# Second products of all eight experts in two-part form, a new order of the steps, and the last group's weights spread by TensorE

### Which function is being tuned?

```python
h = patches(x) @ tok_W.T + tok_b                       # 64 x 92 x 128
z = layernorm(h)
q, k, v = split(z @ w_qkv.T)                           # 8 heads of 64
attn = softmax(q @ k.T / 8)
attn = einsum('bhij,hg->bgij', attn, reattn_w)         # heads mixed
attn = layernorm_over_heads(attn) * ln_g + ln_b
h = h + (attn @ v) @ w_out.T + b_out
z = layernorm(h)
scores = softmax(z @ gate_w.T)
combine = top-2 of scores, scaled to sum 1             # tokens x 8
h1 = relu(einsum('th,ehf->tef', z, w1) + b1)
eo = einsum('tef,efh->teh', h1, w2) + b2
y = einsum('te,teh->th', combine, eo)
return h + y + relu(z @ sw1 + sb1) @ sw2 + sb2
```

### Which lines change?

- UNITS has four entries, so all eight experts' second products are in high and low parts and three float32r products each; the shared expert alone stays one float32 product. This adds the splits H2 and H3 to each iteration that has them.
- STEPS, ORDER_0 and ORDERS_END are new orders, the iteration G = 1 has an order of its own, ORDER_1, and BANKS is new. These lists are left out below except for the last two iterations.
- STILL puts 4, 9, 11 and 4 products without a use ahead of four attention steps of G = 0 and G = 1.
- In the iteration before the last, the T steps make the first products of the last group for all eight experts, and ScalarE keeps relu of them in spread. In the last iteration TensorE spreads the routing weights (S0 to S7: a product with a constant matrix, shares) and VectorE multiplies; the store to DRAM and the loads from it fall away for that group alone.
- The step shift adds the bias to hT_old on GpSimd, and OP is emptied by one VectorE instruction in place of four.

```diff
-UNITS = ("H0", "H1",)
+SHARES = tuple(f"S{e}" for e in range(E))
+PLACES = 5
+UNITS = ("H0", "H1", "H2", "H3",)
 NBANK = 3
-BANKS = [['Z0', 'Z8', 'OP', 'TH2', 'TX2', 'V2', 'Y4', 'Y0', 'V0'],
- ['Z1', 'Z6', 'Z7', 'TK', 'TH', 'TX', 'CT', 'BS', 'Y5', 'Y2', 'Y3'],
- ['Z2', 'Z3', 'Z5', 'Z4', 'V3', 'RT', 'YF', 'Y1', 'Y7', 'Y6']]
+BANKS = [['Z1', 'Z7', 'Z5', 'Z4', 'TK', 'TH', 'TX', 'Y5', 'Y3', 'Y4', 'BS'],
+ ['Z6', 'Z3', 'OP', 'TH2', 'TX2', 'V3', 'YF', 'Y6', 'Y0', 'V0'],
+ ['Z0', 'Z2', 'Z8', 'RT', 'V2', 'CT', 'Y7', 'Y1', 'Y2']]
...
-FILL_BUSY = {}
+STILL = {(0, ("dots", 2)): (4, "Y0"), (0, ("mix", 2)): (9, "Y0"), (1, ("dots", 1)): (11, "OP"), (1, ("av", 1)): (4, "OP")}
...
-    if step in WIDE:
+    if step in WIDE + SHARES:
         return True
...
- [('mix', 0), ('sq', 0), ('av', 0), ('ev', 0), 'Z0', ('rstd', 0), ('scale', 0), 'Z5', 'Z1', 'Z8', ('av', 1),
-  ('ev', 1), 'Z4', 'Z6', 'OP', 'Z2', 'TH2', 'Z7', 'NH2', 'Z3', 'TX2', 'RT', 'R2', 'R3', 'YF', 'CT', 'hold'],
- ['Z8', 'Z3', 'T6', 'Z0', 'Z1', 'T5', 'T2', 'T7', 'T4', 'YF']]
...
+ [('mix', 0), 'Z0', 'Z4', ('av', 0), ('sq', 0), ('ev', 0), 'Z6', ('rstd', 0), ('scale', 0), 'Z7', 'Z8', 'Z3',
+  ('av', 1), ('ev', 1), 'Z2', 'Z5', 'OP', 'TH2', 'Z1', 'NH2', 'TX2', 'RT', 'T0', 'T1', 'R2', 'T2', 'T3', 'T4', 'T5',
+  'T6', 'T7', 'R3', 'YF', 'hold', 'CT'],
+ ['Z8', 'S0', 'S1', 'S2', 'S3', 'S4', 'S5', 'S6', 'S7', 'YF']]
...
+    if isinstance(G, int) and G == 1:
+        return ORDER_1
...
         def wide(step):
 
-            n = [other for other in order(LAST - 1) if other in WIDE].index(step)
-            return [ps_dots[:, 0, :], ps_dots[:, 1, :], ps_mix[:, 0, :], ps_mix[:, 1, :], ps_av[:, :]][n], n + 1
+            steps = order(LAST - 2) + order(LAST - 1)
+            n = [other for other in steps if other in WIDE + SHARES].index(step)
+            places = [ps_dots[:, 0, :], ps_dots[:, 1, :], ps_mix[:, 0, :], ps_mix[:, 1, :], ps_av[:, :]]
+            return places[n % PLACES], n + 1
 
         def bank(step):
             return ps_fill[BANK[step]]
@@ -542,7 +564,7 @@
                 if step == "XO" and exists(G + 2, NG):
                     sp.wait_ge(patch_low, 2 * (G + 2))
                     load(G + 2)
-                if step == "CT":
+                if step == "CT" and exists(G + LAG[step] + 1, NG):
                     g = G + LAG[step]
                     sp.wait_ge(weights_flat, g + 1)
                     sp.dma_start(weights_dram, flat[:, :]).then_inc(weights_stored, 16)
@@ -614,6 +636,14 @@
                         last = pe.matmul(ps[:, 0:128], qkv[:, 8 + k, :], woTb[:, k, :], start=(k == 0), stop=(k == 3))
                     last.then_inc(filled[BANK["pM"]], 1)
 
+            def still_products(step, G):
+
+                count, free = STILL[G, step]
+                wait_free(pe, free, G)
+                columns = act1_split[0][:, 0:4, :].rearrange("p e w -> p (e w)")
+                for _ in range(count):
+                    pe.matmul(bank(free)[:, 0:W], columns[:, 0:128], columns[:, 0:W], start=True, stop=True)
+
             def attention(kind, b, s):
                 if kind == "dots":
 
@@ -655,6 +685,8 @@
 
             def do(step, G):
                 keep_busy(step, G)
+                if (G, step) in STILL:
+                    still_products(step, G)
                 if isinstance(step, tuple):
                     kind, s = step
                     G_of[0] = G
@@ -672,7 +704,19 @@
                         pe.wait_ge(exp_ready, B)
                         pe.wait_ge(aT_ready, B)
                         pe.wait_ge(oT_ready, B)
+                        wait_emptied(pe, "TX2", G)
+                    at_least(pe, wide_emptied, n - PLACES)
                     products(to[:, 0:W], [w[:, int(step[1]), :] for w in w1_split], [m[:, 0:W] for m in x2T])\
+                        .then_inc(wide_filled, 1)
+                    return
+                if step in SHARES:
+                    to, n = wide(step)
+                    if n == E + 1:
+                        pe.wait_ge(shares_ready, 1)
+                        wait_emptied(pe, "CT", G - 1)
+                    pe.wait_ge(wide_emptied, min(n - PLACES, E))
+                    at_least(pe, wide_scaled, n - PLACES - E)
+                    pe.matmul(to[:, 0:W], shares[:, int(step[1]), :], combT[:, :], start=True, stop=True)\
                         .then_inc(wide_filled, 1)
                     return
                 g = G + LAG[step]
@@ -693,11 +737,6 @@
                     if isinstance(G, int):
                         pe.wait_ge(split_ready, len(RAW_SPLITS))
                     pe.wait_ge(oT_ready, SLOTS * g + SLOTS)
-                if FILL_BUSY.get(step, 0) and 0 <= g and G < LAST - 2:
-                    wait_free(pe, step, G)
-                    columns = w1_split[0][:, 0:4, :].rearrange("p e w -> p (e w)")
-                    for _ in range(FILL_BUSY[step]):
-                        pe.matmul(bank(step)[:, 0:W], columns[:, 0:128], columns[:, 0:W], start=True, stop=True)
                 if step == "CT":
                     pe.wait_ge(route, N_ROUTE * (g + 1))
                 if step == "RT" and isinstance(G, int):
@@ -759,10 +798,10 @@
                 elif step == "YF":
                     pe.matmul(ps[:, 0:W], b2_all[:, :], combT[:, :], start=True, stop=False)
                     if direct(G):
-                        experts = [other for other in order(G) if other in EXPERTS + WIDE + (f"Z{E}",)]
+                        experts = [other for other in order(G) if other in EXPERTS + SHARES + (f"Z{E}",)]
                         for other in experts:
-                            if other in WIDE:
-                                pe.wait_ge(wide_emptied, wide(other)[1])
+                            if other in SHARES:
+                                pe.wait_ge(wide_scaled, wide(other)[1] - E)
                             else:
                                 wait_emptied(pe, other, G)
                             e = int(other[1])
@@ -852,6 +891,13 @@
                         attention_rstd(b)
                     return
                 if step in WIDE:
+                    e = int(step[1])
+                    ps, n = wide(step)
+                    wait_emptied(act, f"Z{e}", G)
+                    act.wait_ge(wide_filled, n)
+                    act.activation(spread[:, e, :], ps[:, 0:W], ACT.Relu, bias=vecT[:, e:e + 1]).then_inc(wide_emptied, 1)
+                    return
+                if step in SHARES:
                     return
                 g = G + LAG[step]
                 if step == "R2":
@@ -888,7 +934,8 @@
                     act.activation(x2T[0][:, 0:W], ps[:, 0:W], ACT.Copy).then_inc(high_ready[1], 1)
                 elif step == "CT":
                     wait_filled(act, step, G)
-                    act.activation(flat[:, :], ps[0:E, 0:W], ACT.Copy).then_inc(weights_flat, 1)
+                    if exists(g + 1, NG):
+                        act.activation(flat[:, :], ps[0:E, 0:W], ACT.Copy).then_inc(weights_flat, 1)
                     act.activation(combT[0:ROWS_CT, :], ps[0:ROWS_CT, 0:W], ACT.Copy).then_inc(high_ready[2], 1)
                 elif step in ("Y0", "Y2", "Y4", "Y6"):
                     empty(step, G, yT[:, :, :, int(step[1]), :], chunked(ps))
@@ -1117,12 +1164,14 @@
                 if step in NO_FILL:
                     return
                 if step in WIDE:
+                    return
+                if step in SHARES:
                     e = int(step[1])
                     ps, n = wide(step)
-                    dve.wait_ge(weights_spread[e // 2], 16 * NG)
+                    dve.wait_ge(wide_emptied, wide(f"T{e}")[1])
                     dve.wait_ge(wide_filled, n)
-                    dve.scalar_tensor_tensor(out=act1[:, e, :], in0=ps[:, 0:W], scalar=b1_neg[:, e:e + 1],
-                                             in1=spread[:, e, :], op0=ALU.max, op1=ALU.mult).then_inc(wide_emptied, 1)
+                    dve.scalar_tensor_tensor(out=act1[:, e, :], in0=spread[:, e, :], scalar=b1_neg[:, e:e + 1],
+                                             in1=ps[:, 0:W], op0=ALU.add, op1=ALU.mult).then_inc(wide_scaled, 1)
                     return
                 g = G + LAG[step]
                 ps = bank(step)
@@ -1134,11 +1183,8 @@
                     at_least(dve, held, g)
                     at_least(dve, shifted, G)
                     wait_filled(dve, step, G)
-                    for s in range(SLOTS):
-                        last = dve.scalar_tensor_tensor(out=h2T[:, s, :], in0=ps[:, N * s:N * s + N],
-                                                        scalar=bias_old[:, s:s + 1], in1=hT_old[:, s, :],
-                                                        op0=ALU.add, op1=ALU.add)
-                    last.then_inc(emptied[BANK[step]], 1)
+                    dve.tensor_tensor(h2T[:, :, :], ps[:, 0:W].rearrange("p (s n) -> p s n", n=N), hT_old[:, :, :],
```

(39 more changed lines are left out.)

### What did one profiled run look like?

The page is one execution under the profiler, slowest core; times in us unless marked ns, Lnnn a source line. Parts: engine busy times, 40 slices in busy tenths (PEclk is TensorE's granted clock), DMA queues, the critical chain, the costliest instruction groups (busy, mean ns, idle before and its releaser), DMA issues.

```text
span 632.2 us, 17001 instructions
## 1 busy us (share of the span) xinstructions
PE 604.8 (96%) x6275; PEld 527.6 (83%) x6275; DVE 435.9 (69%) x1322; ACT 406.5 (64%) x1346; POOL 369.5 (58%) x545
## 2 busy tenths in 40 slices
PE   8887889999999999999999999999999999998895
PEld 7767789898989989898989888898988888887773
DVE  4453647778677777778777767777687767776543
ACT  3476657686867767676867667676857767676110
POOL 2754538585766748575756748575756747546100
PEclk9987869999999999999999999999999999999897
DMA  6000030120303030120302030120303020201112
GB/s 233 25 3 26 1 98 26 38 98 10 126 2 109 27 110 26 49 87 14 121 2 111 25 111 25 59 78 14 123 2 121 16 109 3 85 25 42 70 30 91
DMA packets 15459, 37.43 MB, mean 59 GB/s; under 512 B 1808, under 2 KB 4240, under 8 KB 15376
## 3 DMA queue, kind: packets, MB, share of 16 engines
q1 hardware_dynamic: 15376, 36.34, 16.9%
HBM read 33.13 MB, written 3.20 MB: 57 GB/s over the span
## 4 chain that ended last, share of the span: by engine, by line
PE 89%; DVE 3%; ACT 2%; POOL 2%; DMA 2%; issue 1%; SPq 0%; DVEq 0%; POOLq 0%; ACTq 0%
PE ps_fill L413 16%; PE ps_fill L414 14%; PE ps_fill L415 13%; PE ps_mix L641 12%; PE ps_dots L629 11%; PE ps_fill L777 7%; PE ps_av L649 7%; PE ps_fill L569 5%; PE ps_fill L769 2%; PE ps_fill L751 1%; DMA spread<-weights 1%; PE ps_fill L752 1%; PE ps_fill L741 1%; POOL sum L1226 1%; ACT sq L810 1%
## 5 line engine op out<-in xcount | busy, mean ns | idle before, releaser
L802 ACT ACTIVATE ex<-ps_dots,negmax 128x92 f32<-128x92 f32 x384 | 123.9, 334 | 31.3 <-DVE negmax L1069 31.2
L1226 POOL TENSOR_TENSOR sum<-sq 92x384 f32<-92x384 f32 x64 | 64.1, 1002 | 73.7 <-ACT sq L810 73.6
L1220 POOL TENSOR_TENSOR probs<-ex,rinv 128x552 f32<-128x552 f32 x64 | 71.1, 1112 | 57.9 <-DVE rinv L1075 57.9
L1166 DVE SCALAR_TENSOR_TENSOR act<-ps_fill,b_neg,spread 128x368 f32<-128x368 f32 x123 | 68.3, 594 | 28.4 <-PE ps_fill L415 21.7
L641 PEld LDWEIGHTS ps_mix<-mixk,probs 64*92 64x92 f32 x1536 | 69.5, 161 | 18.2 <-issue 10.6
L641 PE MATMUL ps_mix<-mixk,probs 64*92 64x64 f32 x1536 | 78.3, 250 | 3.1 <-DVE aT L1085 2.7
L629 PE MATMUL ps_dots<-xT,yT 128*64 128x92 f32 x1536 | 76.8, 250 | 4.0 <-ACT ex L802 4.0
L629 PEld LDWEIGHTS ps_dots<-xT,yT 128*64 128x64 f32 x1536 | 65.0, 139 | 15.5 <-ACT ex L802 8.3
L802 ACT ACTIVATION_READ_ACCUMULATOR ex<-ps_dots,negmax 128x1 f32 x384 | 77.7, 202 | 0.0
L1085 DVE TENSOR_TENSOR aT<-ps_mix,arstd 92x384 f32<-92x384 f32 x128 | 64.3, 542 | 7.2 <-ACT arstd L820 7.2
L810 ACT ACTIVATE sq<-ps_mix 92x768 f32<-92x768 f32 x64 | 51.6, 806 | 13.2 <-PE ps_mix L641 12.2
(11 more groups left out here) (190 smaller groups left out, 1524.0 us busy)
## 6 DMA issues: line engine op xcount, KB each, us to landing
spread<-weights SPq DMA_DIRECT2D x64, 368.0 KB, 5.3
xin<-in_x SPq DMA_DIRECT2D x16, 372.0 KB, 3.0
out<-fT SPq DMA_DIRECT2D x16, 184.0 KB, 1.9
act<-w_raw SPq DMA_DIRECT2D x1, 576.0 KB, 6.5
w_sb<-w_raw SPq DMA_DIRECT2D x1, 576.0 KB, 7.2
qkv<-qk_raw SPq DMA_DIRECT2D x1, 512.0 KB, 5.1
spread<-tok_raw SPq DMA_DIRECT2D x1, 256.0 KB, 3.8
spread<-wv_raw SPq DMA_DIRECT2D x1, 256.0 KB, 5.3
```

The lines of the kernel that those rows point to most:

```text
L802: last = act.activation(ex[:, s % 2, c, :], ps_dots[:, c // HALF, o:o + N], ACT.Exp, bias=negmax[:, c:c + 1], accum_out=sums[:, s % 2, c:c ...
L1166: dve.scalar_tensor_tensor(out=act1[:, e, :], in0=ps[:, 0:W], scalar=b1_neg[:, e:e + 1], in1=spread[:, e, :], op0=ALU.max, op1=ALU.mult).t ...
L1220: pool.tensor_tensor(probs[:, s % 2, :, :], ex[:, s % 2, :, :], rinv[:, s % 2, :].unsqueeze(2).broadcast_to([128, CHUNKS, N]), ALU.mult).t ...
L1226: pool.tensor_tensor(sum4[:, :, :, :], sq[:, :, 0:4, :], sq[:, :, 4:8, :], ALU.add)\
```

### How fast was the old version?

| what | us |
|---|---|
| time before, median of 3 runs (lowest to highest) | 630.79 (629.08 to 631.88) |
| the profiled execution's own time | 634.0 |
| its span in the profile | 632.2 |
| PE busy in the span | 604.8 (96%) |
| PEld, weight loads | 527.6 (83%) |
| DVE busy | 435.9 (69%) |
| ACT busy | 406.5 (64%) |
| POOL busy | 369.5 (58%) |
| PE's share of the chain that ended last | 89% |
| mean granted TensorE clock | 0.973 of full speed |
| a split of two experts on GpSimd (L489), mean of one | 1.777 |

### Faster or slower?

Run time went down by 1.7%.

| | kernel before | changed kernel |
|---|---|---|
| median, us | 631.34 (629.08 to 632.14) | 620.31 (619.66 to 620.66) |
| profiled span, us | 632.2 | 618.8 |
| PE busy, us | 604.8 (96%) | 598.6 (97%) |
| ACT busy, us | 406.5 | 433.6 |
| POOL busy, us | 369.5 | 421.4 |

The ratio is 0.983, with a 95% interval of 0.9802 to 0.9858: 1.7% faster, 11.0 us. In a later comparison on one chip, with 13 runs of the kernel before (median 631.99, 627.44 to 635.7), the changed kernel took 620.16 (619.66 to 620.78) and the ratio was 0.9801 (0.9761 to 0.984). The execution of the kernel before that was profiled took 634.0 us, 2.7 more than its median.

A forecast was written before the change was run, and what follows sets the result against it. The prediction took TensorE to bound the kernel, busy throughout the steady stretch. From 630.8 us it took 6 for the steady part, 4 for the start and 6 for the end: 615 us, 605 to 626 in 8 of 10 cases.

The forecast's parts named there:

- Its three mechanisms: Cheaper second products in the steady part, 6 us; idle times filled at the start, 4; loads removed at the end, 6.
- TensorE bounds the steady part: Steady iterations: TensorE is busy for all 37.00 us between 300 and 337 us at full clock, so its work counts.
- waits of TensorE behind these splits: Steady iterations, strongest opposing case: GpSimd splits of 1.8 us leave TensorE waiting, then at half clock; 42 us lost, 657 us.
- The steady part, 6 us: 14 iterations: four experts change to three float32r products each, saving 0.11 us apiece, 6 us less.
- The start, 4 us: Start: 28 added products fill TensorE's idle times and the second group's own order shortens them; 4 us less.
- The end, 6 us: End: weight loads, 5.15 us, and second products, 8.22 us, give way to multiplications, 4.9 us; net 6 us less.
- A second term: End: 18 matmul instructions of 8.22 us, part of it at half clock, leave the chain.
- The term against it: End: all eight first products, 4.1 us, stand ahead of the routing's transpose and delay it by that much.

### Why was the prediction right in its direction and too large in two of its terms?

The forecast was 615 us, 605 to 626; measured were 620.3, 11.0 us less than before where 16 were expected. Its three mechanisms were found on the chip, the end at half of its price and the steady part at three quarters.

**The main cause.** No single part carries the gain; three parts do, in three stages. With only four experts in split form the changed kernel took 624.86 us in place of 620.2, so the other four are worth 4.6 us. The new end alone on the kernel before took 629.0 in place of 631.99, 3.0 us (0.9 to 5.1). Of the 11.8 us that lie between 631.99 and 620.16 in one comparison, 4.2 are then left, about 2 to 6 by that interval, for the start and for what the parts do only together. Taking from the changed kernel's start either the added products (623.95 us) or the second group's own order (623.99 us) made it 3.7 and 3.8 us slower. Those two overlap: one keeps the clock over waits at 36 to 60 us, the other removes a wait at 75 to 79 us. Their sum isn't their joint worth, which was not run by itself. The profiled executions add up in the same way: counted to the same point of an iteration, the start is 4.3 us shorter, of which 0.7 are two more iterations with all experts split, so 3.6 for the start; the last iteration but one is 1.2 us shorter in the changed kernel (32.01 to 30.76) and not with the new end alone (31.9).

**TensorE bounds the steady part.** Right. The iteration went from 35.39 to 35.06 us, and back to 35.42 with four experts split and all new orders kept. The added splits on GpSimd, from 24.1 to 27.8 us busy of 37, cost no more than the tenth of a microsecond below. The forecast named waits of TensorE behind these splits, which would have given 657 us; they did not come: over 12 iterations TensorE was busy for all 420.77 us.

**The steady part, 6 us.** Mis-sized: 14 x 0.33 = 4.6 us. The price of the products themselves was right: three float32r products of 0.17 us for one float32 product of 0.62 us, and the second products of an iteration went from 5.11 to 4.66 us, 0.45 less where 0.44 was forecast. But the iteration shrank only by 0.33 us. The step that failed is taking the saving of a block as the saving of the iteration: about 0.1 us of it is lost again in the products behind the block, with no wait of TensorE in the trace, and what slows them stays open. The Trainium skill, FP8 and Floating Point Precision, TensorE Precision Notes, says that true float32 takes four passes through the array. The trace agrees: 368 columns four times at 2.4 GHz are 0.613 us by this estimate, and the profile shows 0.62.

**The start, 4 us.** The mechanism was right: the stretches from 60 to 65 and from 85 to 90 us, where the granted clock was 0.50, are at 1.00. The size came out near, with 4.2 us as the rest and 3.7 or 3.8 us for either half of it, but the forecast had no sum behind its 4 us, so that is in part luck. Without the added products TensorE was busy 1.30 us of the 5 us from 55 to 60, and from 60 to 65 us the granted clock was 0.50. By the Trainium skill, TensorE: Matmul & The Clock Gate, section "What's actually happening", the slow clock is the default state and activity releases it; these rows agree.

**The end, 6 us.** Mis-sized: with the new end alone on the kernel before the time fell by 3.0 us (0.9 to 5.1); the tail, from the last routing's first step on VectorE to the last emptying of a bank, fell from 24.3 to 19.9 us in two single executions, that of the kernel before being 2.7 us above its median. The forecast took away 5.15 us of loads and 8.22 us of second products and put 4.9 us of multiplications and 4.1 us of first products in their place. That is 4.4 us and not 6; only with the store to DRAM, 1.60 us, which it doesn't name, is it 6.0.

The step that failed is that the second products were put behind the eight multiplications as if they cost nothing beside their 4.9 us. TensorE, which works in order, issues all eight spreading products first, and the last three wait for a bank to be emptied by a multiplication (they start at 608.61, 609.12 and 609.63 us), so that the second products began 2.3 us after the first multiplication and then took 5.6: from 607.87 to 615.8 us, 7.9 us and not 4.9.

A second term is uncertain. The 8.22 us of 18 second-product instructions were in part at half clock; at full clock they take 5.6. In the one profiled execution of the kernel before this came behind a wait of 3.92 us. With the route through DRAM put back on the changed kernel, the waits were 1.48, 2.37 and 0.89 us, the clock stayed at full speed, and the kernel was 2.1 us slower; but there a first product shares a PSUM bank with the routing weights, and waiting for it breaks up the long wait. How often the kernel before has the half clock in its end no trace shows; over all executions on one chip the median of its mean granted clock was 0.976, and 0.984 with the new end alone.

The term against it was near: the first products placed ahead of the transpose (T0 to T7) delayed it from 6.1 us after the last routing's first step (605.00 to 611.11) to 9.9 (595.51 to 605.36), by 3.7 us with 4.1 forecast.

### What carries over to other kernels?

Where one engine is busy throughout, price the instruction form by the distance between starts: a float32 product of 368 columns cost as much here as 3.7 float32r products, so that three with split operands pay if the splits fit into other engines' free time; allow for some of the gain to be lost around them (a quarter of it here, with no wait that shows). At a tail, write down the order in which the in-order engine issues, and what each piece needs, before calling a piece hidden. Price a half-clock stretch together with the wait ahead of it: here the wait was broken up where two steps shared a bank, and the half clock was gone. And don't undo one stage's order while banks of another plan stay: here that built an 11 us loss out of a part worth 2 to 3 us.

### What did the runs show of the hardware?

- A change between the two forms of product shows no cost of its own. From the start of two float32 instructions (one product of 368 columns) at 320.36 us to the start of the second float32r product behind them at 321.15 are 0.79 us, which is 0.62 + 0.17; with ten float32 instructions ahead it is 325.97 - 322.71 = 3.26 us, 3.09 + 0.17. The timeline starts the first float32r product while the float32 one is still under way (at 320.69), so the 0.46 us from there to the next start is not its price; the chain of waits gives it 0.17 us.
- The last group's weights come in four loads of 368 KB each. From the issue of the first to the first multiplication that waited for one, three executions took 5.6 us (614.05 to 619.66, 603.10 to 608.66, 610.71 to 616.34); to the last multiplication that a load held up they took 7.4, 8.1 and 8.6 us. The 5.15 and 6.79 us in the chains are different loads of the four.
- Of 13 runs the kernel before spread over 8.3 us (627.44 to 635.7), the changed kernel over 1.1 us in eight. The spread goes with the granted clock: 0.986 in the fastest of the 13, 0.968 in the slowest, 0.997 to 1.000 in the eight. The loads at the end are not all of it, as the kernel with the new end alone still spread over 5.3 us (clock 0.989 to 0.978); how much they add is not shown.
